# Re-housed buffers, a first spline tile in halves, and a new order of all engines, in a convolution-attention-spline kernel

## What was changed

The numbers of instructions of the convolution, the attention and the matmuls stay as they are. What changes:

- The images of q and k lie in two halves of two chunks each, one in the area of ring slot 0 and one in that of slot 2. The images of v lie in the area of slot 1, also in two halves. The accumulator has room for two chunks, used in turn, so that `conv(c)` for c of 2 and 3 waits for the transposes and the norms of chunk c - 2. `hid` moves in with slot 0. `norms` throws its squares into the images (`junk`). The comparison buffer has room for one chunk where it had two. `v` has a stride of 272 columns an image.
- `freed` asks for tile 0 only what lies in slot 0, for tile 1 and tile 2 likewise.
- Tile 0 is made in two halves of 1024 columns from the clamps to the pairs (`part`, `weight`, `upto`).
- `s_sqr` and `s_cube` are one semaphore for each j, so that squares and cubes can run in either order; `distances` and `ranks` can be given in pieces.
- Two PSUM assignments change (`ATTENTION`, `VCONV`), and those of `transposes` and `scores` for chunk 0.
- All lists are reordered. Among others PE starts hidden(0) behind `scores1(1)`, ahead of `scores(2)`, where it stood behind `variance(0, 2)`; DVE begins the splines with three steps of the convolution of chunk 3 still to do; two of four folds are done among the splines of tiles 1 and 2.

With `V_LATE = False` and `NEAR` holding all 20 tiles, `late_v` is not called and the factor in `pairs` stays as it was. ACT has 18 switches of its function table by `touched` where it had 21.

```diff
+V_LATE = False
+SPLIT = (0,)
+NEAR = tuple(range(20))
...
         at(0)
-        img = take(3, IMG_LEN)
-        acc = take(2, ACC_ROWS, IMG)
-        assert used[0] >= 2 * SLOTS * CH
+        images = [take(2, HALF_LEN)]
+        hid = take(T)
+        at(SLOTS * CH)
+        images_v = [take(1, HALF_LEN + (CHUNK_ROWS * ROW if V_LATE else 0))]
+        if not V_LATE:
+            images_v.append(take(1, HALF_LEN))
...
+        at(2 * SLOTS * CH)
+        images.append(take(2, HALF_LEN))
+        acc = [take(2, CHUNK_ROWS, IMG) for u in range(2)]
...
             elif n == 0:
+                eng.wait_ge(s_taps, 18 * NC // 2)
+                eng.wait_ge(s_sq, B)
+                eng.wait_ge(s_z, NC)
+            elif n == 1:
+                eng.wait_ge(s_vps, len(VCONV))
+            else:
                 eng.wait_ge(s_taps, 18 * NC)
-            else:
-                eng.wait_ge(s_vps, NC)
+                eng.wait_ge(s_sq, 2 * B)
                 eng.wait_ge(s_tps, B)
+
+        def part(h):
+            return slice(0, NQ * CH) if h is None else slice(h * NQ // 2 * CH, (h + 1) * NQ // 2 * CH)
+        def weight(h):
+            return 2 if h is None else 1
+        def upto(n, h):
+            return 2 * n + (2 if h is None else h + 1)
...
-        VCONV = (5, 6, 7, 5)
-        ATTENTION = ((2, 3, 4), (5, 6, 7), (2, 3, 4), (2, 3, 4))
+        VCONV = (5, 6, 5, 7)
+        ATTENTION = ((2, 3, 4),) * NC
+        TRANSPOSED = ((7, 5), (0, 1), (0, 1), (0, 1))
+        SCORES = (7, 0, 0, 0)
...
-                def cubes(n, j):
+                def cubes(n, j, h=None):
                     if even:
-                        dve.wait_ge(s_sqr, 2 * n + j + 1)
-                        nc.vector.tensor_tensor(powers[:, j, :], powers[:, j, :], clamps[:, j, :], ALU.mult).then_inc(s_cube, 1)
+                        dve.wait_ge(s_sqr[j], upto(n, h))
+                        nc.vector.tensor_tensor(powers[:, j, part(h)], powers[:, j, part(h)], clamps[:, j, part(h)], ALU.mult)\
+                            .then_inc(s_cube[j], weight(h))
...
 PE's list, from scores1(1) on
             scores1(1, 0)
             scores1(1, 1)
+            hidden(0, 0, 0, 2)
             scores(2)
+            hidden(0, 0, 2, 7)
+            key_sums(1)
+            hidden(0, 0, 7, 9)
+            key_scales(1)
+            hidden(0, 1, 0, 5)
+            centre(1, 1)
             transposes(3, 0)
+            variance(1, 1)
             transposes(3, 1)
+            spread_transposes(2)
...
 DVE's list, from its first spline operation on
-                far_clamp(0)
-                scaled_output(1)
-                choose(2)
+                far_clamp(0, 0)
+                inverse(0, 1)
+                conv(3, 6, 7)
+                keep(0, 1)
+                scale(0, 1)
+                cubes(0, 0, 0)
+                fold(0)
+                far_clamp(0, 1)
+                cubes(0, 1, 0)
                 pairs(0, 0)
+                cubes(0, 0, 1)
+                cubes(0, 1, 1)
                 pairs(0, 1)
+                maxima(1, 0)
                 uppers(0, 0)
                 uppers(0, 1)
+                maxima(1, 1)
                 uppers(0, 2)
                 uppers(0, 3)
+                row_inverse(1)
+                conv(3, 7, 9)
+                key_factor(1)
+                mask_heads(2)
...
 ACT's list, tile 1
+                distances(1, 0, 4)
+                centre_distances(1)
+                near_clamp(1)
+                distances(2, 0, 1)
+                h_copy(0, 1)
+                square(0, 2)
+                squares(1, 1)
                 deviation(0, 2)
+                squares(1, 0)
```

More of the change, by code:

```diff
@@ L567, in spline_steps @@
[L567 to L573, removed]
+                distances(0, 0, 1)
+                square(0, 1)
+                distances(0, 1, 3)
+                centre_distances(0, 0)
+                distances(0, 3, 4)
+                deviation(0, 1)
+                squares(0, 0, 0)
+                centre_distances(0, 1)
+                near_clamp(0, 0)
@@ L586, in spline_steps @@
[L586 to L598, removed]
                 query_out(2)
                 key_out(2)
+                distances(3, 0, 1)
+                silu(2)
@@ L627, in spline_steps @@
+                h_copy(1, 2)
+                deviation(0, 3)
+                touched(ACT.Silu)
+                silu(3)
+                near_clamp(5)
                 squares(5, 0)
                 squares(5, 1)
[L629 removed]
+                distances(6, 0, 1)
                 silu(4)
[L631 removed]
+                distances(6, 1, 4)
                 centre_distances(6)
+                query_out(3)
                 near_clamp(6)
+                squares(6, 0)
@@ L1587, in spline_steps @@
                 residual(2)
-                choose(3)
+                cubes(1, 0)
+                temper(3)
+                pairs(1, 0)
+                pairs(1, 1)
+                compare(3)
+                far_clamp(2)
+                uppers(1, 0)
+                fold(2)
+                uppers(1, 1)
+                uppers(1, 2)
+                ranks(3, 0)
+                shift(3)
+                ranks(3, 1)
+                maxima(2, 0)
+                uppers(1, 3)
+                ranks(3, 2)
@@ L1620, in spline_steps @@
+                inverse(1, 2)
+                x1(3)
+                cubes(4, 1)
+                scale(1, 2)
+                cubes(4, 0)
+                keep(0, 3)
+                pairs(4, 0)
+                far_clamp(5)
+                inverse(0, 3)
+                pairs(4, 1)
+                scale(0, 3)
                 uppers(3, 1)
                 uppers(3, 2)
-                scaled_output(2)
                 uppers(3, 3)
-                cubes(4, 0)
-                far_clamp(5)
@@ new lines, in _ @@
+            row_inverse(0)
+            ranks(1, 1)
+            shift(1)
+            residual(0)
+            ranks(1, 2)
+            key_factor(0)
+            choose(1)
+            conv(3, 0, 1)
+            scaled_output(0)
+            spread_heads(1)
+            conv(3, 1, 2)
+            result(0)
+            conv(3, 2, 3)
+            norm_inverse(2)
+            row_factor(1)
+            conv(3, 3, 4)
+            inverse(1, 0)
+            keep(1, 0)
+            x1(1)
+            scale(1, 0)
@@ L1868, in _ @@
-            temper(2)
-            compare(2)
-            shift(2)
-            ranks(2)
-            key_factor(1)
             dve.wait_ge(s_prep, 1)
```

974 lines of the change are left out of this document (514 added, 460 removed).

## The program it belongs to

```python
x = x + conv_attention(_gn(x))        # block 1
t = _to_tokens(x)                     # 8 x 256 tokens of 128 channels
t = t + attention(_ln_t(t))           # block 2, itself y + its input
t = t + kan(kan(_ln_t(t), w1), w2)    # block 3, 128 -> 512 -> 128
```

## Where the time went without the edit

| What | us |
|---|---|
| median of 3 runs (lowest to highest) | 407.01 (406.88 to 408.67) |
| the profiled execution | 406.66 |
| its span, first to last instruction | 404.9 |
| PE busy in the span | 379.0 |
| DVE busy | 338.0 |
| ACT busy | 311.9 |
| POOL busy | 15.9 |

### Profiler output for the unedited kernel

One profiled execution on the slowest core, in us unless ns is written; L12 is line 12 of the kernel. 1 busy time (PEld: TensorE's weight loads), 2 busy tenths in 40 slices (PEclk: granted clock), 3 DMA queues, 4 the chain that ended last, 5 costly groups with the idle time before them and its releaser, 6 DMA issues.

```text
span 404.9 us, 3415 instructions
## 1 busy us (share of the span) xinstructions
PE 379.0 (94%) x1090; PEld 189.0 (47%) x1090; DVE 338.0 (83%) x470; ACT 311.9 (77%) x390; POOL 15.9 (4%) x21
## 2 busy tenths in 40 slices
PE   3899989969976999999999999999999999999996
PEld 2323545348744444554544455545444444443442
DVE  4798999996989693987796897977797989799992
ACT  1387353464897899899797799978889998999940
POOL 9000100100110000000000000000000000000000
PEclk9999999986988999999999999999999999999999
DMA  8800000000000000000000000000000000000000
GB/s 308 354 0 1 2 0 0 1 2 0 0 2 0 2 0 2 0 0 0 2 0 0 1 26 2 1 0 2 0 0 26 0 1 2 0 0 26 1 1 28
DMA packets 3348, 7.98 MB, mean 20 GB/s; under 512 B 384, under 2 KB 2944, under 8 KB 3072
## 3 DMA queue, kind: packets, MB, share of 16 engines
q1 hardware_dynamic: 2752, 7.08, 4.4%
q10 hardware_dynamic: 576, 0.66, 0.6%
HBM read 6.69 MB, written 1.05 MB: 19 GB/s over the span
## 4 chain that ended last, share of the span: by engine, by line
PE 78%; DVE 16%; issue 2%; DMA 1%; ACT 1%; SPq 0%; DVEq 0%
PE ps L1024 31%; PE ps L1043 31%; DVE arena L1306 6%; PE ps L857 4%; PE ps L334 3%; PE ps L985 2%; DMA x<-in_x 1%; PE ps L973 1%; PE ps L318 1%; PE ps L303 1%; DVE arena L1527 1%; PE ps L848 1%; PE ps L958 1%; DVE arena L1373 1%; DVE arena L1302 1%
## 5 line engine op out<-in xcount | busy, mean ns | idle before, releaser
L1024 PE MATMUL ps<-arena,w 128*128 128x512 f32 x288 | 128.9, 599 | 2.7 <-DVE arena L1535 2.7
L1043 PE MATMUL ps<-arena,w 128*128 128x512 f32 x288 | 124.6, 593 | 0.8 <-DVE x L1459 0.8
L1527 DVE TENSOR_TENSOR arena<-arena 128x2048 f32<-128x2048 f32 x40 | 91.1, 2300 | 25.0 <-ACT arena L543 24.9
L543 ACT ACTIVATE arena<-arena,kn 128x2048 f32<-128x2048 f32 x40 | 78.5, 1993 | 11.0 <-DVE arena L1522 9.0
L1043 PEld LDWEIGHTS ps<-arena,w 128*128 128x128 f32 x288 | 54.5, 190 | 69.1 <-issue 64.8
L1024 PEld LDWEIGHTS ps<-arena,w 128*128 128x128 f32 x288 | 54.4, 192 | 65.4 <-issue 65.0
L1535 DVE SCALAR_TENSOR_TENSOR arena<-arena 128x1024 f32<-128x1024 f32 x40 | 47.7, 1221 | 3.3 <-PE ps L1024 2.8
L1547 DVE SCALAR_TENSOR_TENSOR arena<-arena,vecs 128x512 f32<-128x512 f32 x64 | 44.7, 745 | 1.4 <-PE ps L1024 0.8
L1306 DVE SCALAR_TENSOR_TENSOR arena<-arena,vecs 128x528 f32<-128x528 f32 x64 | 45.6, 779 | 0.0
L520 ACT ACTIVATE arena<-arena,neg_knots 128x512 f32<-128x512 f32 x64 | 40.8, 709 | 1.6 <-DVE arena L1522 1.3
L533 ACT ACTIVATE arena<-arena,kn 128x2048 f32<-128x2048 f32 x20 | 40.0, 2000 | 2.0 <-DVE arena L1527 1.6
(11 more groups left out here) (154 smaller groups left out, 334.1 us busy)
## 6 DMA issues: line engine op xcount, KB each, us to landing
w<-in_w SPq DMA_DIRECT2D x2, 2304.0 KB, 13.3
x<-in_x SPq DMA_DIRECT2D x4, 256.0 KB, 5.0
out<-x SPq DMA_DIRECT2D x4, 256.0 KB, 2.2
arena<-in_wa ACTq DMA_DIRECT2D x1, 288.0 KB, 4.1
arena<-in_wb SPq DMA_DIRECT2D x2, 128.0 KB, 5.5
consts<-in_consts ACTq DMA_DIRECT2D x1, 192.0 KB, 3.0
arena<-in_consts ACTq DMA_DIRECT2D x1, 136.0 KB, 5.5
vecs<-in_vecs ACTq DMA_DIRECT2D x1, 28.0 KB, 4.6
```

The lines of the kernel that those rows point to most:

```text
L543: nc.scalar.activation(powers[:, j, :], clamps[:, j, :], ACT.Square, scale=kn[:, 9:10]).then_inc(s_sqr, 1)
L1024: ins = nc.tensor.matmul(ps[:, HIDDEN_BANKS[m % 2], :], w1[:, k, m * P:(m + 1) * P], operand(n, k), start=(i == 0), stop=(i == SLOTS - 1))
L1043: ins = nc.tensor.matmul(ps[:, OUT, :], w2[:, m, k, :], operand(n, k), start=(m == 0 and i == 0), stop=(m == MT - 1 and i == SLOTS - 1))
L1527: nc.vector.tensor_tensor(powers[:, j, :], powers[:, j, :], clamps[:, j, :], ALU.mult).then_inc(s_cube, 1)
```

## On the chip

Faster: a run takes 4.3% less time than it did.

The changed kernel takes 390.18 us (median; 389.55 to 391.35) against 407.56 for the kernel before on the same chip: ratio 0.957, 95% interval 0.954 to 0.961. Timed again beside three variants it took 390.02, ratio 0.958 (0.956 to 0.959). The forecast was 394 in a range of 387 to 403. The profiled execution took 390.4 us with a span of 388.6.

What follows compares the result with a forecast made beforehand. DVE's stretch ahead of PE's first feed-forward matmul was the bound, with the spline supply close behind. PE would end at 387.5, the supply at 388.2; the later, 13.3 before 401.49, gave 393.4 profiled, 393.7 median, forecast 394, range 387 to 403.

Steps and rivals of the forecast that it cites:

- S: Start of the first feed-forward matmul on PE, forecast at 101.4 us instead of 126.57, 25.2 us earlier.
- 5 of the 7.2: DVE from first tap to first clamp: of 7.2 us idle before, 5 were kept, making the stretch 73.3 us.
- PE behind S: PE work after the first feed-forward matmul: 274.9 us plus 9.7 of steps that now stand behind it, 284.6.
- the slow start of before: PE's first six feed-forward passes in the kernel before, 4.22 us instead of 2.58, counted as already within the 284.6.
- The second slow start: PE waiting for the other half of tile 0 was to cost 1.5 us in slow passes, bounds 0 and 5.
- The supply: Spline operands from ACT and DVE, tiles 1 to 19: end 13.3 us earlier, at 388.2, the later of two ends.
- the 6 us of regained waits: ACT's squares waiting for DVE's far clamp: 6 of 9.0 us regained by near-first order in 13 tiles, bounds +9 and -9.
- The table switch: One added ACT function-table switch between tiles 1 and 19, priced 1.40 us; the skill's 2.66 would end at 389.5.
- The slower one: Rival: chunk 0's transposes behind 23 slow PE matmuls take 19.8 us more, some 18 lost, time 411; chance 0.08.
- Supply holds: Rival: DVE's 7.2 us of idle stay, ACT's waits do not shrink; end 5.1 us earlier, time 402; chance 0.19.
- nothing comes through: Rival: idle and ACT waits stay and the reversed cubes cost 5 us of their bound of 9; time 407; chance 0.06.
- Fuller gain: Rival: DVE keeps no idle before the splines, first feed-forward matmul at 96.4, PE ends at 382.5, time 388; chance 0.12.

Runs made afterwards that it cites:

- near first: The kernel before with separate far and near counts and the near square and cube ahead of the far ones in 11 tiles; 407.16 us, ratio 1.000.
- far first: The changed kernel with the far square and cube ahead of the near ones again in 13 tiles; 395.40 us, ratio 0.968.

## Looking back

### Why the prediction was right, and where it missed

**S.** Forecast 101.4, measured 100.61 and 100.05. Two terms missed in opposite directions in the first profile. The taps start at 20.22, not 18.9; in the second profile they start at 18.92, and PE's first projection is 1.3 earlier as well, and the difference begins with the arrival of the input (last section). The stretch to the first clamp took 70.94, not 73.3: DVE has only 2.08 us of idle there, where I kept 5 of the 7.2 (of the 2.08, 1.73 lie between 40 and 60 us, the longest piece 0.94 waiting for ACT; the hole ahead of the first tap lies outside this window and measures 2.08 by chance). "Much of the idle is handover gaps that no order removes" was wrong: this order removed most of them. From the clamp to S it is 9.45, against 9.2, and here the number is right by luck. My 9.2 are DVE's steps up to the first pair sum, 8.7, and a handover. That pair sum does end 8.94 behind the start of the clamp, at 100.10, but PE did not wait for it: scores1(1), behind ACT's key copy, ended last, half a microsecond later. I had not priced that chain.

**PE behind S.** 284.65 measured, 284.6 worked out from the steps that moved: 9.7 of moved work, 9.73 found. Two misses cancel in this. My 274.9 held the slow start of before, six passes in 4.22 instead of 2.58 us, and the change has no such start, which makes 1.64 too much. PE's waits behind S are 1.57 us instead of 0.82. So the moved steps came to about 10.6 us (an estimate: 283.08 less 274.10 busy, plus 1.64), not 9.7.

**The second slow start.** Forecast 1.5, measured nothing: PE waits 0.39 us for the second half of tile 0, and the passes on either side of it run at full pace (4 in 1.88, 10 in 4.56). With S and this term PE's path ends at 385.3 instead of 387.5. That is the larger miss on PE's path. The run with tile 0 whole shows that the mechanism exists: 3.64 us of waiting, then four passes at half pace, the granted clock at 0.50.

**The supply.** I let it end last, at 388.2; it does not. The distances of tile 19 start at 361.19, where my sum had 364.3 (377.59 less 13.3). Of these 3.1 us, 0.8 come with tile 1 (122.51, not 123.3), and 2.3 lie in the way from tile 1 to 19: 238.68, not 241.0. ACT is busy 224.63 us there (225.5 forecast, so the 2.5 of added work was 1.6), and idle 14.05 instead of the 15.5 that the 6 us of regained waits left. The waits for the far clamp fell to 2.1, a little more than the 3 forecast. Taking the later of two ends was right as a method; the two were 0.7 us apart in the forecast and I took the wrong one, as the supply had about 4 us to spare at tile 9.

**The table switch.** From one load to the next ACT needs 1.50 us when only its touch stands between them (228.98, 230.48, 231.98, 233.49), against the 1.40 that I took. The Trainium skill, "ScalarE: Activation LUTs", What ACT_TABLE_LOAD costs, gives 1.28 for the load and 1.38 for a drain, 2.66 together; the load's 1.28 is in every row here, a drain of that length in none.

**The rivals.** The slower one did not come: the transposes of chunk 0 behind 23 matmuls cost nothing visible, since DVE was busy 68.86 of the 70.94 us and the granted clock was 1.00 from 20.22 to 91.16. (Its price of 19.8 us is 23 matmuls of 0.86 taking twice as long; with 0.88 a pass for 0.43 it is 20.7, which changes nothing.) *Supply holds* and *nothing comes through* kept ACT's waits; these went. *Fuller gain* had the right half of the mechanism (DVE nearly without idle) and an S of 96.4 that was 4 us too early; its time of 388 is 2 us below the median, my 394 is 4 above.

In its own terms the forecast for the profiled execution was 393.4, and it took 390.4, 3.0 less, of which 2.9 in the end of the path (388.2 against 385.26).

### What to carry to other kernels

When one engine is gapless from some point to the end, the end is that point plus the work behind it; price a reorder as the move of the point less the work that is pushed behind it, and then look for a second chain that arrives at the same point, as it caps what more can be gained. An edit of the supply that is worth nothing while the point is late (near first, ratio 1.000 before) can be worth 5 us once it is early (though there it took more of the wait away), so edits are measured in the kernel that has the others. A sum that gives the right start can still name the wrong step as the last one: look in the trace at what released it before shortening anything, as fold(0) shows. A gap of a few us on TensorE is to be priced with the slow passes behind it: here they cost 1.9 us behind 3.64 of waiting, and 3.0 behind 2.91.

### Not expected of the hardware

The pace of PE after a gap near the end. One wait of 0.78 us leaves the 72 passes behind it at 31.17 us, in the change and in most variants. In the profile of far first, after a gap of 2.12 us, two passes and another 0.79 us, the same 72 passes took 34.13, with a granted clock of 0.52 in their first 6.28 us. After a wait of 3.64 us four passes took 3.75 instead of 1.88, at 0.50. Not every execution pays: one of the four of far first kept 1.000.

The arrival of the input. DVE's statistics of x wait for its transfers; from the first profile of the change, and from the second:

```profile
8.51 1.49 DVE L1335 BATCH_NORM_STATS2 stats<-x 128x6 f32<-128x256 f32 x4 [1.88 <-DMA x<-in_x]
```

```profile
7.09 0.75 DVE L1335 BATCH_NORM_STATS2 stats<-x 128x6 f32<-128x256 f32 x2 [0.48 <-DMA x<-in_x]
```

The statistics of the third of four parts start 1.42 us later in the one than in the other, and the first tap 1.30 later (20.22 and 18.92), but S only 0.56: the steps between take up more than half. Differences of half a microsecond in S between kernels are therefore no reading of an edit.
